# The modes pass of a spectral and gradient kernel: three overlapped stages, reordered vertical modes, elementwise sums

### What is the reference?

```python
def _L0_conv_ref(x, W):
    xf = jnp.fft.rfft2(x, axes=(1, 2))
    low = xf[:, :modes, :modes, :]
    out_low = jnp.einsum('bxyc,xycd->bxyd', low, W.astype(xf.dtype))
    ...
    return jnp.fft.irfft2(out_f, s=(h, w), axes=(1, 2))

def _L1_conv_ref(x):
    pooled = _avg_pool3_same(x)
    grad_x, grad_y = _depthwise3(pooled, kx), _depthwise3(pooled, ky)
    return jnp.sqrt(grad_x * grad_x + grad_y * grad_y + EPSILON)

x = x + _L0_conv_ref(_gn(x), L0_conv_W)
x = x + _L1_conv_ref(_gn(x))
```

### Which lines change?

The vertical modes are stored in an order in which the four modes of one part stand next to each other; the tables `fh`, `eh` follow. `xs` has channels innermost. The products of a part are no longer reduced: they are added elementwise to `total`, and reduced once after the eight parts. `mx`, `xt` and `small` have two buffers, the weights are read from `wt` without a copy, and the loops are written out: at step i, TensorE and ScalarE work on the transposes of part i, the way back of part i - 2 and the mixing of part i - 1. VectorE scales two parts ahead. The raw table `hm_raw` shares the space of `split`.

```diff
-    fh = np.concatenate([cos, -sin], 1).reshape(HB, P, RI).transpose(1, 0, 2)
+    order = k.reshape(4, MODES // 4).T.reshape(-1)
+    fh = np.concatenate([cos[:, order], -sin[:, order]], 1).reshape(HB, P, RI).transpose(1, 0, 2)
...
-            xs = sb("xs", [RI, B, C, MODES], at=spectra)
+            xs = sb("xs", [RI, B, MODES, C], at=spectra)
...
-                    nc.scalar.activation(xs[:, b], xps[:], ACT.Copy).then_inc(modes_used, 1)
+                    nc.scalar.activation(xs[:, b], xps[:].rearrange("r (c p) -> r p c", p=MODES), ACT.Copy).then_inc(modes_used, 1)
...
-        mx = sb("mx", [RI, B, 2, 4, C], at=mod)
-        prod = sb("prod", [RI, 2, B, C, 4], at=mod)
-        part_sum = sb("part_sum", [RI, 2, BG], at=mod)
+        mx = sb("mx", [RI, 2, B, 2, 4 * C], at=mod)
+        prod = sb("prod", [RI, B, 4 * C], at=mod)
+        total = sb("total", [RI, 2, B, 4 * C], at=mod)
...
-        xt = sb("xt", [P, MODES, B, 4], at=mod)
-        wst = sb("wst", [P, MODES, C], at=mod)
+        xt = sb("xt", [P, 2, MODES, B, 4], at=mod)
...
+        small = [ps(f"small{i}", [P, 512], mod) for i in range(2)]
...
         def of_part(t, s):
-            return t.rearrange("r b c (a e) -> r b a c e", a=4)[:, :, :, :, s]
+            return t[:, :, 4 * s:4 * s + 4, :]
+        def mixed_of(s, v):
+            return mx[:, s % 2, :, v].rearrange("r b (a c) -> r b c a", a=4)
+        def of_modes(rows, s, v):
+            return split[rows, :, :, v, 4 * s:4 * s + 4]
...
                 def scaled(s):
+                    if s > 0:
+                        dve.wait_ge(xt_ps, s)
                     V.tensor_tensor(sx[:], of_part(xs[:], s), r0c[:, :, None, :].to_broadcast([RI, B, 4, C]),
                                     ALU.mult).then_inc(sx_done, 1)
                 scaled(0)
+                scaled(1)
...
-                def part(s, last=False):
-                    if not last:
-                        dve.wait_ge(xt_ps, s + 1)
-                        scaled(s + 1)
-                        dve.wait_ge(mixed, s + 1)
-                        alone(dve, passed)
-                        V.tensor_copy(wst[:], wt[:, s + 1]).then_inc(wst_done, 1)
+                def then_part(ins):
+                    ins.then_inc(part_link, 1)
+                    part_count[0] += 1
+                    dve.wait_ge(part_link, part_count[0])
+                part_count = [0]
+                for s in range(PARTS):
+                    if s + 2 < PARTS:
+                        scaled(s + 2)
                     for v in range(2):
                         dve.wait_ge(modes_hi, 2 * s + v + 1)
-                        alone(dve, passed)
-                        ins = V.tensor_tensor(of_part(split[RI:P, :, :, v], s), mx[:, :, v],
-                                              of_part(split[0:RI, :, :, v], s).bitcast(F32), ALU.subtract)
+                        ins = V.tensor_tensor(of_modes(slice(RI, P), s, v), mixed_of(s, v),
+                                              of_modes(slice(0, RI), s, v).bitcast(F32), ALU.subtract)
                     ins.then_inc(modes_lo, 1)
-                    def then_part(step, ins):
-                        ins.then_inc(part_link, 1)
-                        dve.wait_ge(part_link, s * 2 + step)
-                    y = mx[:, :, 0]
-                    V.tensor_tensor(prod[:, 0].rearrange("r b c a -> r b a c"), y, of_part(xs[:], s), ALU.mult)
-                    then_part(1, V.tensor_tensor(prod[:, 1].rearrange("r b c a -> r b a c"), y, y, ALU.mult))
-                    if isinstance(s, int) and s == 0:
-                        V.tensor_copy(dc[:], mx[0:1, :, 0, 0, :])
+                    y = mx[:, s % 2, :, 0]
+                    for i, other in enumerate((of_part(xs[:], s).rearrange("r b a c -> r b (a c)"), y)):
+                        if s == 0:
+                            last = V.tensor_tensor(total[:, i], y, other, ALU.mult)
+                            continue
+                        then_part(V.tensor_tensor(prod[:], y, other, ALU.mult))
+                        last = V.tensor_tensor(total[:, i], total[:, i], prod[:], ALU.add)
+                        if i == 0:
+                            then_part(last)
+                    last.then_inc(mx_used, 1)
+                    dve.wait_ge(mx_used, s + 1)
+                    if s == 0:
+                        V.tensor_copy(dc[:], mx[0:1, 0, :, 0, 0:C])
                         for row in (0, MODES):
                             for i in range(2):
-                                ins = V.memset(prod[row:row + 1, i, :, :, 0], 0.0)
-                        then(ins)
-                    sums_of = prod[:].rearrange("r i b (g s) a -> r (i b g) (s a)", s=GROUP)
-                    dst = sxy if isinstance(s, int) and s == 0 else part_sum
-                    then_part(2, V.tensor_reduce(dst[:].rearrange("r i g -> r (i g)"), sums_of, axis=AX.X, op=ALU.add))
-                    if dst is part_sum:
-                        V.tensor_tensor(sxy[:], sxy[:], part_sum[:], ALU.add).then_inc(mx_used, 1)
-                    else:
-                        dve.sem_inc(mx_used, 1)
-                    dve.wait_ge(mx_used, s + 1)
-                parts(dve, part)
+                                ins = V.memset(total[row:row + 1, i, :, 0:C], 0.0)
+                        then_part(ins)
+                half, quarter = prod[:, :, 0:2 * C], prod[:, :, 2 * C:3 * C]
+                for i in range(2):
+                    then_part(V.tensor_tensor(half, total[:, i, :, 0:2 * C], total[:, i, :, 2 * C:], ALU.add))
+                    then_part(V.tensor_tensor(quarter, half[:, :, 0:C], half[:, :, C:], ALU.add))
+                    last = V.tensor_reduce(sxy[:, i].rearrange("r (b g) -> r b g", b=B),
+                                           quarter.rearrange("r b (g s) -> r b g s", s=GROUP), axis=AX.X, op=ALU.add)
+                    then_part(last)
...
                 def transposed(s):
                     act.wait_ge(xt_ps, s + 1)
-                    xp = small[:].rearrange("p (b r q) -> p r q b", b=B, r=2)
+                    if s > 1:
+                        act.wait_ge(mixed, s - 1)
+                    xp = small[s % 2][:].rearrange("p (b r q) -> p r q b", b=B, r=2)
                     for v, (r, scale) in enumerate([(0, 1.0), (1, -1.0), (1, 1.0), (0, 1.0)]):
-                        last = A.activation(xt[:, :, :, v], xp[:, r], ACT.Copy, scale=scale)
+                        last = A.activation(xt[:, s % 2, :, :, v], xp[:, r], ACT.Copy, scale=scale)
                     last.then_inc(xt_done, 1)
-                transposed(0)
-                def part(s, last=False):
+                def columns(s):
+                    if s > 0:
+                        act.wait_ge(back, s * TB)
                     act.wait_ge(mixed, s + 1)
-                    need(act, back, s * TB)
                     A.activation(os[:].rearrange("p v (k q) -> p k q v", k=4),
                                  ops[:, :, 0:256].rearrange("p k (q v) -> p k q v", v=32), ACT.Copy).then_inc(os_done, 1)
-                    if not last:
-                        transposed(s + 1)
-                    need(act, mx_used, s)
-                    flat = mx[:].rearrange("r b v a d -> r (b v a d)")
+                def results(s):
+                    if s > 1:
+                        act.wait_ge(mx_used, s - 1)
+                        act.wait_ge(modes_lo, s - 1)
+                    flat = mx[:, s % 2].rearrange("r b v c -> r (b v c)")
                     for i in range(TB):
                         act.wait_ge(back, s * TB + i + 1)
                         A.activation(flat[:, i * 512:(i + 1) * 512], ops_t[i % 2][:], ACT.Copy).then_inc(back_used, 1)
                     act.wait_ge(back_used, (s + 1) * TB)
-                    alone(act, passed)
                     for v in range(2):
-                        A.activation(of_part(split[0:RI, :, :, v], s), mx[:, :, v], ACT.Copy).then_inc(modes_hi, 1)
-                parts(act, part)
+                        A.activation(of_modes(slice(0, RI), s, v), mixed_of(s, v), ACT.Copy).then_inc(modes_hi, 1)
+                for i in range(PARTS + 2):
+                    if i < PARTS:
+                        transposed(i)
+                    if i >= 2:
+                        results(i - 2)
+                    if 1 <= i <= PARTS:
+                        columns(i - 1)
...
                 def transposes(s):
...
-                def part(s, last=False):
+                def mix(s):
                     pe.wait_ge(xt_done, s + 1)
-                    pe.wait_ge(wst_done, s + 1)
-                    need(pe, os_done, s)
-                    alone(pe, passed)
+                    if s > 0:
+                        pe.wait_ge(os_done, s)
...
-                                    ops[rows, k, q * 32:(q + 1) * 32], wst[rows, k * (MODES // 4) + q],
-                                    xt[rows, k * (MODES // 4) + q].rearrange("c b v -> c (b v)"),
```

(98 more changed lines are left out.)

### Where does the old version spend its time?

One profiled execution on the slowest core, in us unless ns is written; L12 is line 12 of the kernel. 1 busy time (PEld: TensorE's weight loads), 2 busy tenths in 40 slices (PEclk: granted clock), 3 DMA queues, 4 the chain that ended last, 5 costly groups with the idle time before them and its releaser, 6 DMA issues.

```text
span 4542.6 us, 137377 instructions
## 1 busy us (share of the span) xinstructions
PE 4066.6 (90%) x48474; PEld 2544.0 (56%) x48474; DVE 3816.0 (84%) x5959; ACT 3134.9 (69%) x4490; POOL 550.1 (12%) x1025
## 2 busy tenths in 40 slices
PE   5898997349999999999999999999999999999974
PEld 2333333236666666666666666666666666666643
DVE  5999997639898889898888988898989897988874
ACT  1222223438888888888887888788888887888764
POOL 2000000001111111211111111111111211111000
PEclk8999998569999999999999999999999999999987
DMA  9999995065666666666666666666667665666663
GB/s 288 389 380 390 381 381 212 0 152 157 172 184 180 179 164 180 173 178 175 178 171 172 182 175 166 170 182 170 183 164 184 176 180 151 178 184 173 181 143 85
DMA packets 203100, 893.05 MB, mean 197 GB/s; under 512 B 53425, under 2 KB 53874, under 8 KB 130738
## 3 DMA queue, kind: packets, MB, share of 16 engines
q1 hardware_dynamic: 177202, 859.92, 64.0%
q0 software_dynamic: 25216, 24.37, 2.8%
HBM read 603.03 MB, written 281.09 MB: 195 GB/s over the span
## 4 chain that ended last, share of the span: by engine, by line
PE 71%; issue 4%; DMA 1%; ACT 1%; SPq 0%; POOL 0%; DVE 0%; POOLq 0%; ACTq 0%; DVEq 0%
PE gps L993 52%; PE yps L934 15%; PE mps L912 3%; PE mps L934 1%; DMA out_dram<-xb 1%; DMA strip_y<-aside 0%; DMA xb<-x_dram 0%; ACT aside L1061 0%; SPq L832 0%; PE mps L967 0%; ACT mag L1104 0%; DMA g_t<-strip_y 0%; POOL stage L872 0%; ACT phi L1079 0%; POOL strip_y L884 0%
## 5 line engine op out<-in xcount | busy, mean ns | idle before, releaser
L993 PE MATMUL gps<-phi,hmat 64*128 64x512 f32 (+1 forms) x10368 | 1622.4, 397 | 25.5 <-issue 14.0
L993 PE MATMUL gps<-plo,hmat 64*128 64x512 f32 (+1 forms) x10368 | 1503.0, 372 | 16.7 <-issue 16.7
L1087 ACT ACTIVATE sq<-gps 128x1024 f32<-128x1024 f32 x1168 | 1199.8, 1027 | 444.8 <-PE gps L993 444.8
L993 PEld LDWEIGHTS gps<-phi,hmat 64*128 64x128 f32 x10368 | 861.7, 187 | 555.7 <-issue 462.2
L993 PEld LDWEIGHTS gps<-plo,hmat 64*128 64x128 f32 x10368 | 955.5, 187 | 200.3 <-issue 27.4
L1165 DVE TENSOR_TENSOR ssum<-sq 128x512 f32<-128x512 f32 x1168 | 808.2, 692 | 239.9 <-ACT sq L1087 151.9
L1148 DVE TENSOR_TENSOR xb<-xb,yps 128x520 f32<-128x520 f32 x1152 | 797.5, 692 | 210.9 <-PE yps L934 210.2
L1097 ACT ACTIVATE mag<-ssum,eps_t,gscale 128x512 f32<-128x512 f32 x1152 | 939.8, 816 | 0.0
L1175 DVE SCALAR_TENSOR_TENSOR xb<-xb,mean,mag 128x516 f32<-128x516 f32 x1152 | 865.3, 751 | 20.3 <-issue 19.9
L934 PE MATMUL yps<-g_t,eh_t 64*32 64x260 f32 x18432 | 796.1, 395 | 57.8 <-issue 56.7
L1156 DVE TENSOR_TENSOR plo<-xb,phi 128x520 fp32r<-128x520 f32 x1168 | 810.9, 694 | 25.2 <-ACT phi L1079 0.5
(11 more groups left out here) (105 smaller groups left out, 1397.2 us busy)
## 6 DMA issues: line engine op xcount, KB each, us to landing
xb<-x_dram SPq DMA_DIRECT2D x1152, 256.0 KB, 4.6
xa<-x_dram SPq DMA_DIRECT2D x128, 2048.0 KB, 14.1
out_dram<-xb SPq DMA_DIRECT2D x576, 448.0 KB
raw<-mixed_modes POOLq DMA_DIRECT2D x484, 32.0 KB, 4.3
mixed_modes<-split SPq DMA_DIRECT2D x8, 1024.0 KB
strip_y<-aside POOLq DMA_DIRECT2D x256, 16.2 KB, 3.6
g_t<-strip_y SPq DMA_DIRECT2D x4, 1040.0 KB, 7.2
wt<-w_dram POOLq DMA_DIRECT2D x32, 128.0 KB, 12.0
```

The source lines that it names most:

```text
L993: last = T.matmul(gps[s.two][:, d].rearrange("p (r v) -> p r v", r=RB)[:, blocks], hmat[rows, v, d, near], part[rows, s.three, blocks, u * ...
L1087: A.activation(sq[:, s.two], gps[s.two][:], ACT.Square).then_inc(sq_done, 1)
```

### What were the times without the change?

| | |
|---|---|
| time before, median of 3 runs (lowest to highest) | 4552.91 us (4546.18 to 4565.38) |
| the profiled execution's own time | 4544.05 us |
| its span | 4542.6 us |
| forward pass, until about | 758 us |
| modes pass with its stores and reloads, until the first matmul of the gradient pass | 758 to 981 us |
| in that stretch: busy PE / DVE / ACT | 68.5 / 115.9 / 81.3 us |
| in that stretch: granted TensorE clock | 0.57 |
| busy PE / DVE / ACT over the span | 90% / 84% / 69% |
| granted TensorE clock over the span | 0.956 |

### What did the forecast say?

A loop between VectorE and ScalarE, not any engine's busy time, was taken to bound each part of the modes pass; savings over its steps, less the copy's loss, made 29 us, giving 4523 us, between 4502 and 4539.

### What happened to the run time?

The edit saved 1.1% of the run time.

The changed kernel takes 4504.51 us (median of six executions, 4491.25 to 4560.38) beside 4549.55 us for the kernel before in the same set of runs. The ratio is 0.9889, with a 95% interval from 0.9866 to 0.9912. In a second set of runs the same kernel gave 4534.74 us beside 4552.30 us, ratio 0.9964 (0.9936 to 0.9993): its ten executions there fall at two levels, 4479 to 4520 us (median 4515.83) and 4549 to 4560 us, and only an execution of the lower level was profiled.

The account below looks back on a forecast made before the run.

Parts of the forecast that it names:

- the three stages keep the loop: Modes pass: scaling still stands behind the previous part's products in VectorE's order, so a part takes about 18.8 us.
- contiguous operations of 1024 elements take 1.24 us: VectorE's products, sums and scaling: products and sums take 5.0 instead of 7.1 us, scaling 1.24 instead of 1.91.
- the remainder and the rounded copy don't gain: Modes pass: both still read `mx` one strided element at a time, so their times were left unchanged.
- The sum of 29 us: Modes pass: savings of all steps, with 1 us at the start and 1 us lost in copying `xs`, make 29 us.
- start, until the first remainder: Start of the modes pass: a saving of 1 us.
- first step: Modes pass, first of six steps between first and seventh remainder: saves about 4.8 us, having no reduction there.
- four steps of the loop: Modes pass, four of the six steps between first and seventh remainder: each saves 2.8 us through shorter VectorE work.
- step to the seventh remainder: Modes pass, last of six steps: saves 9 us, its transposes being done and only the way back left.
- step to the eighth: Modes pass, the eighth, which took 15.9 us before: saves about 4 us.
- strided copy of `xs`: Modes pass, copy of `xs`: a loss of 1 us because it becomes strided.
- the sum needs no term behind the stores of the modes pass: Behind the modes pass: the stores stay as they are, and no saving was counted there.
- The strongest way to the other side: Modes pass: VectorE no faster on these layouts, a part about 0.7 us longer, kernel about 4555 us; no separate chance given.

### Why was the prediction right in its mechanism and short in its size?

The forecast was 4523 us, a gain of 30; measured were 4504.5 us, a gain of 45 by the medians and of 50 by the ratio.

**The main cause.** The modes pass became 37.9 us shorter, from its first ScalarE instruction to its first store (179.3 to 141.4 us, 141.4 again in a second profile). Two things make most of it. Each part is bound by one loop: VectorE's remainder, products and scaling, then transposes, evictions and the rounded copy, then the next remainder. Its VectorE operations became shorter on contiguous operands, and a part takes 18.3 us instead of 21.6. And in the last two parts the mixing is already done ahead, so they take 11.3 and 10.5 us instead of 21.6 and 15.9. The layouts and elementwise sums alone, in the old loops, shortened the stretch by 18.5 us; the stages alone, with the old VectorE work, by 22.3 us, 15.6 of it in the last two steps. The rest of the gain lies behind the modes pass, mainly in the gradient pass (12.4 us in the first profile), and its cause is open (below).

**That the three stages keep the loop, so that a part stays far above any engine's busy time: right.** When VectorE scaled three parts ahead instead of two, a part fell to between 10.1 and 12.7 us and the stretch to 104.9 us, and the kernel to 4452.9 us (ratio 0.9796 to the kernel before).

**That contiguous operations of 1024 elements take 1.24 us: right;** they took 1.22 us. That the remainder and the rounded copy don't gain, since one of their operands still goes in single elements: right, 1.92 us for the remainder after 1.93, and 1.97 for the copy as before.

**The sum of 29 us: too small, and this is the step that failed.** It sized the modes pass at 29 us where 37.9 were measured, and it put the gradient pass behind at nothing (see below). Its terms, forecast and measured; a step goes from one remainder to the next:

| term | forecast, us | measured, us |
|---|---|---|
| start, until the first remainder | 1 | 2.7 |
| first step | 4.8 | 6.1 |
| four steps of the loop | 4 x 2.8 = 11.2 | 13.3 |
| step to the seventh remainder | 9 | 10.3 |
| step to the eighth | 4 | 5.5 |
| strided copy of `xs` | -1 | 0 |
| sum | 29 | 37.9 |

Each step of the loop gave 3.3 instead of 2.8 us. The forecast priced the new operations against all of the 7.1 us between remainder and scaling, of which 0.50 us were a gap at the end of the rolled loop. The shorter operations alone, in the old rolled loop, gave 2.30 us a part. The rest lies between operations: that gap is gone, from the end of scaling to the rounded copy 6.53 us became 6.24, and from the copy's start to the remainder 2.25 became 2.00. With the loop written out alone, and no other edit, a part took 20.9 instead of 21.6 us: the rolled loop itself costs about 0.7 us a turn in this kernel. At the start, the mixing of the first part stopped on issue for 1.6 us instead of 3.4. The copy of `xs`, for which 1 us of loss was forecast, took 1.02 us in both layouts, though it now reads PSUM in steps of 128 bytes.

**That the sum needs no term behind the stores of the modes pass: wrong.** The gradient pass was 12.4 us shorter in one profile of the new kernel and 27.8 us in another. Writing out the modes loop alone made the kernel 33 us faster (4519.57 beside 4552.30 us, the slowest of its executions at 4527.12 and the fastest of the other's at 4539.10), with only 3.1 us in the modes stretch and, in its profile, 19.3 us in the gradient pass behind it. In the kernel with the rolled loops and the new layouts the whole time fell by as much as the modes stretch (20 and 18.5 us), in the written-out one with scaling three parts ahead by more (101 and 74 us). That writing out this loop saves about 30 us outside the modes pass is shown; that they lie in the gradient pass rests on one profile of each kernel, and by what they are saved is open. It is not the granted clock: TensorE stood at the lower of its two levels (1.2 GHz) for 155 us of the gradient pass with the loop written out and for 147 us before. How much of this the new kernel keeps is open too: it was about 50 us faster by the ratio in one set of runs (0.9889), and in a second 17.6 us by the medians (4534.74 beside 4552.30 us) and 36.5 us by its five fastest executions, beside the 37.9 us of the modes pass.

**The strongest way to the other side, that VectorE would not run faster on these layouts: it did not come.** The waits on issue of the written-out mixing came, 12.1 us over the eight parts where the kernel before had 8.2, and cost little, since a part has 18.3 us and TensorE is busy for 67.5 us in all eight. They show once the loop is gone: with scaling three parts ahead, the part with a mixing stopped for 1.26 and 2.46 us took 12.7 instead of 10.2 us. The Trainium skill, page Runtime: NRT & Kernel Launch, section Instruction fetch mechanics, says that instructions come in blocks of 256 and that crossing a block is mostly hidden. The trace agrees on the size, since 128 matmuls with their 128 weight loads stand between two stops, but not on the hiding: the stops ahead of such blocks were up to 2.5 us.

### What carries over to other kernels?

Before a pipeline is deepened, follow one period of the trace from an instruction back to itself: if the loop runs through an instruction that only stands in the wrong place of one engine's order (here the scaling behind the products), more buffers and stages gain little more than the drain (the last parts, which nothing follows), and moving that one instruction gains more (a further 36 us here, after 38 for the whole change). Price the operations of such a loop by the layout of each operand, and price the gaps between them apart, since they shrink when a rolled loop is written out. And time the whole kernel, since code in one pass can move the time of the next.

### What did the runs show of the hardware that was not expected?

- Writing out a loop in one pass went with a later pass of the same text that was 19.3 us of 3511.7 shorter, with TensorE's waiting on issue ahead of `yps` (its matmuls that transform the modes back) at 44.6 instead of 56.7 us, and at no better granted clock.
- A rolled loop cost about 0.7 us a turn in a chain through three engines: a part took 21.58 us rolled and 20.91 us written out.
- Two halves of a change that shorten different pieces of the same loop added up almost exactly (2.30 us for the layouts and sums and 0.98 us for the stages, against 3.32 us a part).
